# Layer 3's attention: values and sums in one product, sums moved to the value rows, one division

## The chip, the core and the metric

The kernel runs on one core of a Trainium2 chip. The core has TensorE (PE in the profile, matrix products into the PSUM banks; PEld is its loading of weights), VectorE (DVE), ScalarE (ACT), GpSimd (POOL) and SyncE (SP, which issues DMAs). They run side by side, each with its own queue of instructions in order, and wait for one another on semaphores. The metric is the device time of one execution in microseconds, the median of the runs.

## The reference

Four layers run one after the other on x, 8 batches of 100 tokens with 512 features, against a context of 361 rows. Only the last, layer 3, is touched. It has 32 query heads of 16 features and 8 key and value heads, each of which serves four query heads:

```
scores = jnp.einsum('bkgld,bksd->bkgls', q, k) * scale
scores = scores + encoder_attention_mask[:, :, None, :, :]
attn = jax.nn.softmax(scores, axis=-1)
out = jnp.einsum('bkgls,bksd->bkgld', attn, v)
out = out.transpose(0, 3, 1, 2, 4).reshape(b, l, H)
out = out @ Wo + bo
x = out + hidden_state
```

A layer norm ends it. The kernel leaves the exponentials undivided: it computes the products of exponentials and values, the sums of the exponentials, and divides the one by the other afterwards.

## The kernel before, in words

`layer3_attention` is written out by hand as one loop over 256 heads for each engine; the order of the code in the loop is the order of the work. The heads come batch by batch, 32 a batch; this document calls them x = 0 to 31 within a batch. In a batch, the first 16 are those of the even value heads (group e = 0), the other 16 those of the odd ones (e = 1); within a group they go by pair m = 0 to 3 and query head g = 0 to 3.

For one head TensorE makes the scores (L3359, 100 by 363, one of three PSUM banks), VectorE adds the mask, takes the maximum and leaves the shifted scores in SBUF (L3448, a ring of 8), ScalarE takes the exponential (L3411), and four heads later (TURN) TensorE transposes the result in three chunks of 121 (L3367). ScalarE copies the transposed chunks of the even heads (L3418), VectorE those of the odd ones (L3455).

When a group of 16 heads is there, the value products follow (`attend`). `ATTEND` lists the places x at which TensorE inserts a piece: for e = 0 at x = 22, 23, 25, 27, 29, 31 of the same batch, for e = 1 at x = 5 to 10 after 32, so in the next batch's loop, where the key projection at x = 10 follows the last. There are two kinds of piece for each chunk j: part 0 is the value product (L3382) and part 1 the sum product (L3385), which multiplies the same transposed exponentials by a tile of ones and zeros. Either consists of four products, one for each pair m, each on its own 32 of the 128 output partitions: 16 rows for the even head of the pair and 16 for the odd one. The tile of values holds, for each e, the 16 value columns in its half and zeros in the other half, so both groups add up in one bank; the ones are laid out in the same way, so that the sums come out on the very rows of the values they belong to.

From x = 12 on, every second head, VectorE takes a reciprocal of 100 columns of sums (L3435) and multiplies it with the values into `attT` (L3437), four pairs of instructions for the batch before.

In between the next batch is prepared: TensorE projects its keys at x = 10 to 13 (L3082) and its values at x = 17, 18, 19, 20, 24, 26 (L3091); ScalarE copies the keys (x = 15), rounds them (x = 16) and stacks their parts (L3111, every second head from x = 17, and x = 31); VectorE splits off the rests (L3117, x = 20, 22, 24, 26) and copies the values (L3126, x = 27 and 29). GpSimd spreads the queries of a coming batch (L3071) and sums the two parts of the context of the one after (L3061). In the last batch nothing is prepared. Afterwards `layer3_output` multiplies `attT` with Wo (L763, in `project_tokens`).

Of the kernel before, what the change touches and what calls it, by code (L numbers as in the profile page):

```python
# [22 lines left out]
ALU = mybir.AluOpType  # L23
ACT = mybir.ActivationFunctionType
AX = mybir.AxisListType

P = 128
# [3107 lines left out]
def layer3_queries(nc, k, ins, ctx, queries, batch):  # L3135

    with ExitStack() as own:
# [24 lines left out]
        def _(pool):  # L3162
            k.sems.clear_ended(pool)
            for s in range(2):
                pool.memset(batch.values[s][:], 0.0)
                pool.memset(batch.cT[s][:, :, S:N3], 0.0)
                pool.memset(batch.keys[s][:, :, N3:EVEN3].bitcast(F32), 0.0)
                last = pool.memset(batch.mask_add[s][:, S:N3], MASKED)
# [83 lines left out]
def layer3_attention(nc, k, ins, ctx, queries, batch, attT, later):  # L3252
# [9 lines left out]
    SCORES = 3  # L3262
    PIECES = 2 * NT3
# [13 lines left out]
    with ExitStack() as own:  # L3277
# [6 lines left out]

        ones = sb("ones3", [T3, 2, R])
        mask_add, mask_loaded, headed = batch.mask_add, batch.mask_loaded, batch.headed
# [6 lines left out]
        ps_turned = psum_banks(nc, own, "turned3_", 2)  # L3293
        ps_att, ps_sums = psum_banks(nc, own, "att3_", 2)

        ones_ready = sem("ones_ready3")
        scored = sem("scored3")
# [31 lines left out]
        def _(pool):  # L3329
            k.sems.clear_ended(pool)  # L3330
            pool.memset(ones[:, 0, 0:DH3], 1.0)
            pool.memset(ones[:, 0, DH3:R], 0.0)
            pool.memset(ones[:, 1, 0:DH3], 0.0)
            pool.memset(ones[:, 1, DH3:R], 1.0).then_inc(ones_ready, 1)
            for m in range(EARLY3, PAIRS):
# [12 lines left out]
        def _(pe):  # L3348
            pe.wait_ge(ones_ready, 1)

            def scores(h):
# [18 lines left out]

            def attend(b, e, piece):
                j, part = divmod(piece, 2)
                group = 2 * b + e
                if piece == 0:
                    wait_probsT(pe, GROUP * group + GROUP - 1)
                    if e == 0:
                        pe.wait_ge(batch.values_copied, b + 1)
                        if b:
                            pe.wait_ge(att_copied, Q3 * b)
# [7 lines left out]
                if piece == PIECES - 1:  # L3387
                    mm.then_inc(attended, 1)

            for h in range(HEADS + ATTEND[1][-1] + 1 - H3):  # L3390
                if h < HEADS:
# [6 lines left out]
                if b < B and x in ATTEND[0]:  # L3398
                    attend(b, 0, ATTEND[0].index(x))
                if b + 1 < B:  # L3400
                    if 0 <= x - KEYS < KT:
                        batch.project_keys(pe, work, b + 1, x - KEYS)
                    if x in VALUES:
                        batch.project_values(pe, work, b + 1, VALUES.index(x))

        @block.scalar
        def _(act):
            for h in range(HEADS + TURN):
                if h < HEADS:
# [3 lines left out]
                x = h - TURN  # L3413
                if x >= 0 and x % 2 == 0:
# [5 lines left out]
                b, x = divmod(h, H3)  # L3420
                if b + 1 < B:
                    if x == KEYS_COPY:
# [7 lines left out]
        def _(dve):  # L3430
            def copy_attended(b, g):
                if g == 0:
                    dve.wait_ge(attended, 2 * (b + 1))
                columns = slice(g * L, (g + 1) * L)
                dve.reciprocal(inverse[:, columns], ps_sums[:, columns]).then_inc(inverted, 1)  # L3435
                dve.wait_ge(inverted, Q3 * b + g + 1)
                dve.tensor_tensor(attT[:, g, b * L:(b + 1) * L], ps_att[:, columns], inverse[:, columns], ALU.mult  # L3437
                                  ).then_inc(att_copied, 1)

            for h in range(HEADS + DIVIDE + 2 * Q3):  # L3440
                b, x = divmod(h, H3)
# [159 lines left out]
```

## Time and profile before

| | us |
|---|---|
| median of three runs | 3368.26 |
| lowest and highest run | 3365.68, 3368.28 |
| span of the profiled execution | 3377.8 |
| TensorE busy in it | 3059.4 (91%) |
| VectorE, ScalarE, GpSimd busy | 1934.5, 1493.1, 879.2 |
| layer 3's attention, in the profiled execution | from 3003 to 3331 |

A profile shows one execution. Times in it are counted from the start of its span. Busy time of an engine is time in which it works on an instruction; matmuls overlap, so a busy TensorE can still be short of its peak. The clock is the share of TensorE's full clock that was granted: 1.00 is 2.4 GHz and 0.50 is 1.2 GHz. A row of the timeline gives the start, the duration, the engine, the line of the kernel, the operation, the tiles (out<-in) and a count; in brackets stands how long the engine was idle before it and what it waited for. A piece of four products of `attend` appears as 8 records, and a float32 product as two.

### The profile page before, as it was taken

The page shows a single profiled execution, that of the slowest core. Times are in us where ns is not written, and L with a number is a line of the kernel's source. Part 1 is how long each engine was busy: PE and PEld are TensorE (multiplying, and loading weights), DVE is VectorE, ACT ScalarE, POOL GpSimd, SP SyncE. Part 2 cuts the span into 40 slices and gives each one's busy share as a digit, 9 for nine tenths or more (in the row PEclk, how much of TensorE's full clock was granted, in tenths as well). Part 3 has the DMA queues.
Part 4 walks back from the last instruction along what each step waited for, and adds up shares of the span by engine and source line. Part 5 has one row for each costly group of instructions (what it writes and reads, how often), then busy time and mean ns, then how long its engine had stood idle before and what let it go on. Part 6 is the DMA issues. An engine that isn't in the chain of part 4 may idle for free. (4 is left out here: it accounts for less than half of the span.)

```text
span 3377.8 us, 48217 instructions
## 1 busy us (share of the span) xinstructions
PE 3059.4 (91%) x17461; PEld 2582.4 (76%) x17461; DVE 1934.5 (57%) x3934; ACT 1493.1 (44%) x3436; POOL 879.2 (26%) x903
## 2 busy tenths in 40 slices
PE   5999898888879789999999988999999997989997
PEld 4777498575534689989899888998989987955663
DVE  2444533539952666665665775657556555147774
ACT  2444442330121344465544644446544454247771
POOL 0222400326621311141010531105001141055632
PEclk9999999989989899999999999999999998988997
DMA  4131020110010410124110340103301023021110
GB/s 126 66 99 40 26 75 1 49 29 0 0 38 0 135 46 27 46 70 131 36 54 20 93 142 28 54 20 92 118 27 54 20 82 103 1 76 40 59 23 20
DMA packets 131966, 182.78 MB, mean 54 GB/s; under 512 B 17743, under 2 KB 99548, under 8 KB 131740
## 3 DMA queue, kind: packets, MB, share of 16 engines
q1 hardware_dynamic: 119012, 143.96, 13.9%
q0 software_dynamic: 12544, 35.77, 3.4%
q8 instruction: 140, 2.29, 0.3%
q14 instruction: 86, 0.70, 0.1%
q10 hardware_dynamic: 184, 0.05, 0.0%
HBM read 165.88 MB, written 13.86 MB: 53 GB/s over the span
## 5 line engine op out<-in xcount | busy, mean ns | idle before, releaser
L71 PE MATMUL l2a<-l_arena,l_arena 128*128 128x400 f32 (+2 forms) x1856 | 651.9, 351 | 39.5 <-DVE l_arena L2798 16.3
L72 PE MATMUL l2a<-l_arena,l_arena 128*128 128x400 f32 (+2 forms) x1856 | 632.7, 341 | 0.0
L73 PE MATMUL l2a<-l_arena,l_arena 128*128 128x400 f32 (+2 forms) x1856 | 632.5, 341 | 0.0
L71 PEld LDWEIGHTS l2a<-l_arena,l_arena 128*128 128x128 f32 (+1 forms) x1856 | 352.4, 190 | 62.3 <-issue 53.2
L72 PEld LDWEIGHTS l2a<-l_arena,l_arena 128*128 128x128 f32 (+1 forms) x1856 | 353.8, 191 | 2.7
L73 PEld LDWEIGHTS l2a<-l_arena,l_arena 128*128 128x128 f32 (+1 forms) x1856 | 352.6, 190 | 2.0
L2663 ACT ACTIVATE l_arena<-l2a 121x384 fp32r<-121x384 f32 (+1 forms) x208 | 99.7, 480 | 441.9 <-PE l2a L2438 441.9
L2458 PE MATMUL l2a<-l_arena,l_arena 121*128 121x384 f32 (+1 forms) x768 | 279.3, 364 | 3.2 <-DVE l_arena L2864 3.2
L2460 PE MATMUL l2a<-l_arena,l_arena 121*128 121x384 f32 (+1 forms) x768 | 263.9, 344 | 0.0
L2459 PE MATMUL l2a<-l_arena,l_arena 121*128 121x384 f32 (+1 forms) x768 | 263.2, 343 | 0.0
L2313 POOL DMA_DIRECT2D p_dram_layer<-l_arena x128 | 62.7, 495 | 727.1 <-DVE l_arena L2864 725.4
L2842 DVE TENSOR_REDUCE neg_max_layer<-l2a 128x1 f32<-128x362 f32 (+1 forms) x208 | 110.9, 533 | 203.1 <-PE l2a L73 195.9
L3411 ACT ACTIVATE probs<-probs,neg_max 100x363 f32<-100x363 f32 x256 | 151.4, 595 | 92.4 <-DVE neg_max L3448 88.8
L3448 DVE CUSTOM_DVE_ANT_0 probs<-scores,mask 100x363 f32<-100x363 f32 x256 | 134.1, 532 | 81.3 <-PE scores L3359 76.4
L2887 DVE TENSOR_TENSOR l_arena<-Qp_layer,l_arena 128x400 fp32r<-128x400 f32 x256 | 162.1, 694 | 20.9 <-ACT l_arena L2704 19.9
L432 POOL TENSOR_SCALAR probs<-probs,inverse 100x464 f32<-100x464 f32 x128 | 83.6, 653 | 299.8 <-DVE inverse L636 299.7
L3367 PEld LDWEIGHTS turned<-ident,probs 100*121 100x121 f32 x768 | 127.4, 208 | 39.2 <-ACT probs L3411 26.3
L2830 DVE TENSOR_TENSOR l_arena<-Qp_layer,l_arena 128x512 fp32r<-128x512 f32 (+1 forms) x208 | 139.3, 671 | 30.8 <-ACT l_arena L2622 30.8
L3367 PE MATMUL turned<-ident,probs 100*121 100x100 f32 x768 | 136.9, 292 | 19.9 <-ACT probs L3411 13.6
L2458 PEld LDWEIGHTS l2a<-l_arena,l_arena 121*128 121x128 f32 x768 | 144.5, 188 | 6.0 <-DVE l_arena L2864 3.8
L2864 DVE TENSOR_TENSOR l_arena<-l2a,l_arena 121x384 fp32r<-121x384 f32 (+1 forms) x208 | 112.8, 542 | 63.0 <-ACT l_arena L2663 62.9
L2459 PEld LDWEIGHTS l2a<-l_arena,l_arena 121*128 121x128 f32 x768 | 145.0, 189 | 2.2
(441 smaller groups left out, 7012.0 us busy)
## 6 DMA issues: line engine op xcount, KB each, us to landing
l_arena<-in_L_xattn_wq_dram SPq DMA_DIRECT2D x32, 512.0 KB
l_arena<-in_L_xattn_wk_dram SPq DMA_DIRECT2D x32, 512.0 KB
l_arena<-in_L_xattn_wv_dram SPq DMA_DIRECT2D x32, 512.0 KB, 3.6
l_arena<-in_L_xattn_wo_dram SPq DMA_DIRECT2D x64, 256.0 KB, 2.7
l_arena<-ctxT_hi POOLq DMA_DIRECT2D x16, 724.0 KB, 4.5
l_arena<-ctxT_lo POOLq DMA_DIRECT2D x16, 724.0 KB, 6.0
l0mlp_staged<-in_L_xattn_mlp_w_dram SPq DMA_DIRECT2D x16, 512.0 KB, 4.1
l2mlp_staged<-in_L_xattn_w_fc_dram SPq DMA_DIRECT2D x16, 512.0 KB, 4.2
```

The source lines that it names most:

```text
L71: pe.matmul(out, cut_a(a.hi), cut_b(b.hi), start=start, stop=False)
L72: pe.matmul(out, cut_a(a.hi), cut_b(b.lo), start=False, stop=False)
L73: return pe.matmul(out, cut_a(a.lo), cut_b(b.hi), start=False, stop=stop)
L2458: pe.matmul(out, c_hi[s][0:T2, n, rows], probsT.hi[0:T2, n, ring], start=(n == 0), stop=False)
L2459: pe.matmul(out, c_hi[s][0:T2, n, rows], probsT.lo[0:T2, n, ring], start=False, stop=False)
L2460: mm = pe.matmul(out, c_lo[s][0:T2, n, rows], probsT.hi[0:T2, n, ring], start=False, stop=(n == NT2 - 1))
L2830: dve.tensor_tensor(Qt[i % 2].lo[:, :, 0:n], Qp[:, :, c, rows], Qt[i % 2].hi[:, :, 0:n].bitcast(F32), ALU.subtract).then_inc(qt_lo, 1)
L2864: dve.tensor_tensor(probsT.lo[0:T2, :, cols], ps_t[i % 2][0:T2, 0:NT2 * P].rearrange("p (n l) -> p n l", l=P)[:, :, 0:n], probsT.hi[0:T2, ...
L2887: dve.tensor_tensor(u[h % 2].lo[:, t, :].rearrange("p (b q) -> p b q", q=L), head_columns(Qp, h)[:, t], u[h % 2].hi[:, t, :].bitcast(F32). ...
L3367: mm = pe.transpose(ps_turned[h % 2][0:T3, j * L:(j + 1) * L], probs[h % PROBS][:, j * T3:(j + 1) * T3], k.ident[0:L, 0:L])
L3411: act.activation(probs[h % PROBS][:], probs[h % PROBS][:], ACT.Exp, bias=neg_max[:, h % H3:h % H3 + 1], scale=-1.0).then_inc(exped, 1)
L3448: dve.tensor_tensor_reduce(probs[h % PROBS][:], ps_scores[h % SCORES][0:L, 0:N3], mask_add[b % 2][:], -1.0, 3e38, ALU.add, ALU.min, neg_ma ...
```

## The change

The halves of the value tiles that held zeros now hold ones (the memset of `batch.values`). A value product then gives, on 16 of its 32 rows, the values of group e, and on the other 16 the sums of the same group. The two groups can no longer add up in one bank; each has its own (`ps_att[e]`), and the sum products and their bank are gone. `ATTEND` has three places for each group: x = 22, 25, 28, and x = 5, 7, 9 of the next batch.

The sums of group e now stand on the rows of the values of the other group. ScalarE copies each bank to SBUF (`saved_att`), group 0 at x = 30 and group 1 at x = 10 of the next batch, and for group 0 it also makes a copy multiplied by a column that is one on the group's own rows and zero on the others (`masked_att`). At x = 14 TensorE multiplies the saved tiles with two 128 by 128 tiles of zeros and ones (`swap`), which move each sum to the partner's rows; the result goes to bank 0 of `ps_att`. VectorE takes the four reciprocals at x = 15 to 18, joins the values of both groups in one instruction at x = 19 (`combine`) and divides in one instruction at x = 20 (`divide`). At the beginning of the stage GpSimd blanks `swap`, and VectorE fills it from the identity and derives the columns of own rows, before its first head.

```
-                pool.memset(batch.values[s][:], 0.0)
+                pool.memset(batch.values[s][:], 1.0)
...
-    ATTEND = ([22, 23, 25, 27, 29, 31], [2 * GROUP + 5 + i for i in range(PIECES)])
+    ATTEND = ([22, 25, 28], [2 * GROUP + 5, 2 * GROUP + 7, 2 * GROUP + 9])
+    SAVE = (30, 10)
+    SWAP = 14
...
-    DIVIDE = 12
+    DIVIDE = 15
+    COMBINE = DIVIDE + Q3
...
+            for e in range(2):
+                pool.memset(swap[e][:], 0.0).then_inc(blank, 1)
...
                 for m in range(PAIRS):
-                    if part == 0:
-                        pe.matmul(ps_att[R * m:R * (m + 1), 0:Q3 * L], batch.values[b % 2][:, j, m, e, :],
-                                  probsT[group % 2][m][:, j, :], start=(e == 0 and j == 0), stop=(e == 1 and j == NT3 - 1))
-                    else:
-                        mm = pe.matmul(ps_sums[R * m:R * (m + 1), 0:Q3 * L], ones[:, e, :], probsT[group % 2][m][:, j, :],
-                                       start=(e == 0 and j == 0), stop=(e == 1 and j == NT3 - 1))
...
+                    mm = pe.matmul(ps_att[e][R * m:R * (m + 1), 0:Q3 * L], batch.values[b % 2][:, j, m, e, :],
+                                   probsT[group % 2][m][:, j, :], start=(j == 0), stop=(j == NT3 - 1))
...
+            def swap_sums(b):
+                if b == 0:
+                    pe.wait_ge(swap_ready, 2)
+                pe.wait_ge(att_saved, 3 * (b + 1))
+                for e in range(2):
+                    mm = pe.matmul(ps_att[0][:, 0:Q3 * L], swap[e][:].rearrange("p m e d -> p (m e d)"), saved_att[e][:],
+                                   start=(e == 0), stop=(e == 1))
+                mm.then_inc(swapped, 1)
...
+            def save_attended(b, e):
+                act.wait_ge(attended, 2 * b + e + 1)
+                if b:
+                    act.wait_ge(combined, b)
+                src = ps_att[e][:, 0:Q3 * L]
+                act.activation(saved_att[e][:], src, ACT.Copy).then_inc(att_saved, 1)
+                if e == 0:
+                    if b == 0:
+                        act.wait_ge(rows_made, 2)
+                    act.activation(masked_att[:], src, ACT.Copy, scale=own_rows[0][:]).then_inc(att_saved, 1)
...
+                dve.reciprocal(inverse[:, columns], ps_att[0][:, columns]).then_inc(inverted, 1)
...
+                dve.scalar_tensor_tensor(whole_att[:], saved_att[1][:], own_rows[1][:], masked_att[:], ALU.mult, ALU.add
+                                         ).then_inc(combined, 1)
...
+                dve.tensor_tensor(attT[:, :, b * L:(b + 1) * L], whole_att[:].rearrange("p (g l) -> p g l", l=L),
+                                  inverse[:].rearrange("p (g l) -> p g l", l=L), ALU.mult).then_inc(att_copied, 1)
...
+            dve.wait_ge(blank, 2)
+            for e in range(2):
+                dve.tensor_copy(swap[e][:, :, e, :], halves[:, :, 1 - e, :]).then_inc(swap_ready, 1)
+            for e in range(2):
+                dve.wait_ge(swap_ready, 2 - e)
+                dve.tensor_reduce(own_rows[e][:], swap[1 - e][:].rearrange("p m e d -> p (m e d)"), AX.X, ALU.add
+                                  ).then_inc(rows_made, 1)
...
-                if b and x - DIVIDE in range(0, 2 * Q3, 2):
-                    copy_attended(b - 1, (x - DIVIDE) // 2)
+                if b and x - DIVIDE in range(Q3):
+                    invert_sums(b - 1, x - DIVIDE)
+                if b and x == COMBINE:
+                    combine(b - 1)
+                if b and x == COMBINE + 1:
+                    divide(b - 1)
```

## Rows read from the trace of the kernel before

**Rows 1.** The page's first line: the span.

```profile
span 3377.8 us, 48217 instructions
```

**Rows 2.** Windows, two middle batches: stretch, length, busy per engine (instructions), clock, DMA.

```profile
3136.85:3173.78 36.93, 34.01 (x261) 22.16 (x257) 28.80 (x98) 27.94 (x59) 21.39 (x14) 1.00 0.14 45
3211.14:3248.42 37.28, 35.20 (x260) 23.79 (x256) 29.11 (x98) 28.04 (x59) 21.40 (x14) 0.95 0.29 50
```

**Rows 3.** Windows, one batch by stretches; busy in order PE, PEld, DVE, ACT, POOL.

```profile
3136.85:3150.49 13.64, 11.62 (x76) 9.14 (x72) 12.18 (x38) 10.05 (x23) 8.62 (x5) 1.00 0.00 0
3150.49:3161.33 10.84, 10.84 (x93) 6.44 (x92) 9.09 (x34) 9.26 (x20) 0.95 (x1) 1.00 0.01 2
3161.33:3165.72 4.39, 3.48 (x28) 2.91 (x24) 3.36 (x13) 3.94 (x10) 4.16 (x4) 1.00 0.80 245
3165.72:3173.78 8.06, 8.06 (x70) 3.66 (x69) 4.17 (x15) 4.70 (x10) 7.67 (x6) 1.00 0.19 70
```

**Rows 4.** Windows around changes of the clock (third figure from the end).

```profile
3018.00:3023.00 5.00, 5.00 (x23) 3.91 (x22) 2.67 (x9) 2.10 (x4) 4.76 (x4) 0.71 0.81 278
3041.00:3059.00 18.00, 18.00 (x85) 10.63 (x86) 9.43 (x35) 10.18 (x22) 13.86 (x10) 0.53 0.28 90
3178.00:3180.50 2.50, 1.86 (x13) 1.31 (x11) 2.47 (x8) 1.73 (x4) 2.37 (x2) 1.00 0.00 0
3180.50:3183.00 2.50, 2.19 (x11) 2.03 (x11) 2.44 (x9) 2.46 (x6) 2.28 (x1) 0.66 0.00 0
3290.50:3323.00 32.50, 31.09 (x140) 18.86 (x144) 15.68 (x50) 13.48 (x28) 0.00 (x0) 0.50 0.00 1
```

**Rows 5.** Timeline of TensorE at full clock: start, duration, engine, line, operation, tiles.

```profile
3022.85 0.39 PE L3359 MATMUL scores<-keys,q_heads 96*100 96x364 f32 x1
...
3023.32 0.39 PE L3359 MATMUL scores<-keys,q_heads 96*100 96x364 f32 x1
...
3137.29 0.61 PE L3359 MATMUL scores<-keys,q_heads 96*100 96x364 f32 x1
...
3138.39 0.61 PE L3359 MATMUL scores<-keys,q_heads 96*100 96x364 f32 x1
...
3167.17 0.88 PE L3385 MATMUL att<-probsT,ones 121*32 121x400 f32 x8
...
3168.62 0.88 PE L3382 MATMUL att<-probsT,values 121*32 121x400 f32 x8
```

**Rows 6.** Timeline of TensorE at half clock, in the last batch.

```profile
3308.11 1.56 PE L3385 MATMUL att<-probsT,ones 121*32 121x400 f32 x8
3309.60 0.62 PE L3359 MATMUL scores<-keys,q_heads 96*100 96x364 f32 x1
...
3310.50 0.61 PE L3359 MATMUL scores<-keys,q_heads 96*100 96x364 f32 x1
```

**Rows 7.** Timeline of TensorE: float32 products of 128x128 by 400 columns.

```profile
2992.26 8.23 PE L3186 MATMUL l3q_ps<-xT,Wq_grouped 128*128 128x400 f32 x24
```

**Rows 8.** Groups by line: tiles, shapes, count | busy us, mean ns | idle before.

```profile
L3224 DVE SCALAR_TENSOR_TENSOR queries_lo<-l3q_ps,params,queries_hi 128x400 fp32r<-128x400 f32 x8 | 5.1, 634 | 22.2 <-ACT queries_hi L3202 22.2
L3202 ACT ACTIVATE queries_hi<-l3q_ps,params 128x400 fp32r<-128x400 f32 x8 | 4.8, 594 | 23.2 <-PE l3q_ps L3186 23.2
```

**Rows 9.** Timeline of VectorE: the first reciprocal of a batch and the next maximum.

```profile
3139.50 0.78 DVE L3435 RECIPROCAL inverse<-att 128x100 f32<-128x100 f32 x1
...
3140.49 0.53 DVE L3448 CUSTOM_DVE_ANT_0 probs<-scores,mask 100x363 f32<-100x363 f32 x1
```

**Rows 10.** Timeline of TensorE: the first key projection of the stage.

```profile
3016.16 1.58 PE L3082 MATMUL work<-cT,Wk 128*128 128x363 f32 x2 [3.93 <-POOL cT L3061]
```

**Rows 11.** Timeline of all engines in the first batch, around the key split (L3117).

```profile
3036.14 3.26 POOL L3061 TENSOR_TENSOR cT<-cT_hi,cT_lo 128x1444 f32<-128x1444 f32 x1
...
3036.68 3.12 DVE L3117 TENSOR_TENSOR keys<-keysT,keys_hi 32x363 fp32r<-32x363 f32 x1
...
3040.90 0.53 PE L3367 MATMUL turned<-ident,probs 100*121 100x100 f32 x3 [2.00 <-DVE probsT L3455]
```

More of the change, by code:

```diff
@@ L3283, in sem @@
             return k.sems.take(name)
-        ones = sb("ones3", [T3, 2, R])
+        swap = [sb(f"swap3_{e}", [P, PAIRS, 2, DH3]) for e in range(2)]
+        own_rows = [sb(f"own_rows3_{e}", [P, 1]) for e in range(2)]
+        saved_att = [sb(f"saved_att3_{e}", [P, Q3 * L]) for e in range(2)]
+        masked_att = sb("masked_att3", [P, Q3 * L])
+        whole_att = sb("whole_att3", [P, Q3 * L])
         mask_add, mask_loaded, headed = batch.mask_add, batch.mask_loaded, batch.headed
@@ L3293, in layer3_attention @@
         ps_turned = psum_banks(nc, own, "turned3_", 2)
-        ps_att, ps_sums = psum_banks(nc, own, "att3_", 2)
-        ones_ready = sem("ones_ready3")
+        ps_att = psum_banks(nc, own, "att3_", 2)
+        blank, swap_ready = sem("swap_blank3"), sem("swap_ready3")
+        rows_made = sem("own_rows_made3")
+        att_saved = sem("att_saved3")
+        swapped = sem("swapped3")
+        combined = sem("combined3")
         scored = sem("scored3")
@@ L3330, in _ @@
             k.sems.clear_ended(pool)
[L3331 to L3334, printed above, removed]
+            for e in range(2):
+                pool.memset(swap[e][:], 0.0).then_inc(blank, 1)
             for m in range(EARLY3, PAIRS):
@@ L3348, in _ @@
         def _(pe):
-            pe.wait_ge(ones_ready, 1)
             def scores(h):
@@ L3369, in turn, with attend @@
                 mm.then_inc(turned, 1)
-            def attend(b, e, piece):
-                j, part = divmod(piece, 2)
+            def attend(b, e, j):
                 group = 2 * b + e
-                if piece == 0:
+                if j == 0:
                     wait_probsT(pe, GROUP * group + GROUP - 1)
@@ L3399, in _ @@
                     attend(b, 0, ATTEND[0].index(x))
+                if b and x == SWAP:
+                    swap_sums(b - 1)
                 if b + 1 < B:
@@ L3407, in _ @@
         def _(act):
-            for h in range(HEADS + TURN):
+            def save_attended(b, e):
[8 more added lines that the diff above has]
+                    act.activation(masked_att[:], src, ACT.Copy, scale=own_rows[0][:]).then_inc(att_saved, 1)
+            for h in range(HEADS + SAVE[1] + 1):
                 if h < HEADS:
@@ L3413, in _ @@
                 x = h - TURN
-                if x >= 0 and x % 2 == 0:
+                if 0 <= x < HEADS and x % 2 == 0:
                     act.wait_ge(turned, x + 1)
@@ L3420, in _ @@
                 b, x = divmod(h, H3)
+                if b < B and x == SAVE[0]:
+                    save_attended(b, 0)
+                if b and x == SAVE[1]:
+                    save_attended(b - 1, 1)
                 if b + 1 < B:
@@ L3430, in _, with invert_sums, combine, divide @@
         def _(dve):
-            def copy_attended(b, g):
+            def invert_sums(b, g):
                 if g == 0:
-                    dve.wait_ge(attended, 2 * (b + 1))
+                    dve.wait_ge(swapped, b + 1)
+                    if b:
+                        dve.wait_ge(att_copied, b)
                 columns = slice(g * L, (g + 1) * L)
[L3435 to L3440, printed above, removed]
+                dve.reciprocal(inverse[:, columns], ps_att[0][:, columns]).then_inc(inverted, 1)
+            def combine(b):
+                dve.wait_ge(att_saved, 3 * (b + 1))
+                if b:
+                    dve.wait_ge(att_copied, b)
+                dve.scalar_tensor_tensor(whole_att[:], saved_att[1][:], own_rows[1][:], masked_att[:], ALU.mult, ALU.add
+                                         ).then_inc(combined, 1)
+            def divide(b):
+                dve.wait_ge(combined, b + 1)
+                dve.wait_ge(inverted, Q3 * (b + 1))
+                dve.tensor_tensor(attT[:, :, b * L:(b + 1) * L], whole_att[:].rearrange("p (g l) -> p g l", l=L),
+                                  inverse[:].rearrange("p (g l) -> p g l", l=L), ALU.mult).then_inc(att_copied, 1)
+            halves = k.ident[:].rearrange("p (m e d) -> p m e d", m=PAIRS, e=2)
+            dve.wait_ge(blank, 2)
[5 more added lines that the diff above has]
+                                  ).then_inc(rows_made, 1)
+            dve.wait_ge(rows_made, 2)
+            for h in range(HEADS + COMBINE + 2):
                 b, x = divmod(h, H3)
```

9 lines of the change are left out of this document (5 added, 4 removed).

## The prediction

> **What bounds the kernel now.** I read the page first for the size of the thing: the profiled execution spans 3377.8 us [rows 1], 9.5 us (0.3%) more than the median of the runs, 3368.3. I work out a difference on the profiled execution and take it off the median. The attention of layer 3 is a tenth of the span; 0.2% of the kernel, 6.7 us, is about the least that a measurement of it can tell from no change.
>
> Then the stage by batches, from one batch's first key projection to the next one's [rows 2]: 36.93 us for a batch at full clock, of which TensorE is busy 34.01, VectorE 28.80, ScalarE 27.94. Three of the six middle batches are like this one, and three like the other row, 37.3 us with a mean clock of 0.95; the mean of the six is 37.1. So TensorE comes first, but the two others are at three quarters, and work taken from TensorE pays only until one of them ends last.
>
> Where in a batch that happens is the next thing to read. I call the heads of a batch x = 0 to 31, in the order of the loop. The windows by stretch [rows 3] fall into two sorts. In x = 22 to 31 and x = 5 to 9 (second and fourth row), where the value and the sum products sit, TensorE is busy without a break. In x = 10 to 21 (first) VectorE is busy 12.18 of 13.64 and TensorE waits for it; in x = 0 to 4 (third) ScalarE is busy 3.94 of 4.39. Only the first sort can pay for products that are taken away.
>
> The last view is the clock. It fell to 0.5 after a stretch in which TensorE was busy 1.86 of 2.50 us, with no long gap; it stayed at 0.5 for 32.5 us in the last batch, and for most of 18 us in the first [rows 4]. That is the second thing that this change moves.
>
> **What is removed.** Six sum products a batch: three chunks for each of two groups, each of four products in four column strips. At full clock a head that carries a product takes TensorE 1.45 us, from a sum product to the next value product, and a bare head 0.47, from score to score [rows 5]; so a removed product gives back up to 0.98. At the lower clock a product is 1.49 us and a bare head 0.90 [rows 6].
>
> **What is added.** (1) Two products of 128x128 by 400 columns a batch at x = 14, four records: 24 such records take 8.23 us [rows 7], so 1.37 us, in a place where TensorE isn't the last. (2) On ScalarE two copies of 128x400 at x = 30 and one at x = 10; the nearest row is 0.594 us [rows 8], so 1.2 and 0.6 us at most; I take 1.0 and 0.5, as neighbours overlap a little. (3) On VectorE the four reciprocals stay (0.78 each); four divisions go, and one combining and one dividing instruction of 128x400 come, 0.634 each by the nearest row [rows 8]. A reciprocal with its division takes 0.99 us from start to start [rows 9], so 3.96 a batch before, and after it 4 x 0.78 + 2 x 0.63 = 4.4 at most, or about 4.0 if they overlap as the others do; I take no change. (4) At the start VectorE builds the 0/1 tiles before its first head, four small instructions: 1 to 1.5 us alone, and up to 6 if each must wait out one of GpSimd's that run beside them. TensorE stands idle 3.93 us at the first key projection, where it waits for GpSimd's sum of the context [rows 10], so 3.9 us of that are covered. I take 0, and +2 for the other end. Ones in place of zeros in a memset cost nothing. Nor do the new waits: ScalarE's copies at x = 30 and x = 10 and VectorE's reciprocal at x = 15 each follow, on their own queue, a head whose score TensorE issued after the products that they wait for. If that cover were gone, VectorE's maxima and ScalarE's exponentials would stand behind them.
>
> **What moves.** The reciprocals start at x = 15 and no longer at x = 12, and stand in four heads in a row. Before, the first began 2.65 us after the stretch [rows 3, 9]. Now four heads with a key projection (1.10 each, [rows 5]), a bare head and the 0/1 products come first, and then the next maximum, about 1.0: 4.4 + 0.47 + 1.37 + 1.0 = 7.2. By then VectorE has served three heads more, at 0.67 each (3.36 us for five heads, [rows 3]), 2.0. So its backlog ends 7.2 - 2.65 - 2.0 = 2.6 us later, and VectorE goes into x = 22 to 31 as the last one.
>
> **The batch at full clock.** x = 22 to 31: TensorE loses 3 x 0.98 of 10.84 and has 7.9; VectorE has 9.1 [rows 3]; ScalarE 9.26 and the two copies, 10.3. Both stretches together, led by VectorE: 24.48 + 2.6 - (10.84 - 9.1) = 25.3. x = 0 to 4: ScalarE still has the copies of x = 30 before it, and the value product at x = 5 needs its last transposed copy, so 4.39 becomes about 4.3. x = 5 to 9: TensorE goes from 8.06 to 8.06 - 3 x 0.98 = 5.1 and ScalarE has 4.70, so here the whole gain arrives. Sum: 25.3 + 4.3 + 5.1 = 34.7 us, 2.4 below the mean of 37.1.
>
> **The clock.** Between the value product at x = 28 and that at x = 5 TensorE now has nothing but bare heads, at ScalarE's pace: in x = 29 to 4 eight heads in some 7.5 us, with the two copies in the middle. By [rows 3] (3.48 us for five heads) TensorE is busy 0.70 a head, so 5.6 of 7.5, three quarters, and less around the copies. That is what stood before the fall in [rows 4]. I expect a fall there in about four of the six middle batches. Its price: in x = 5 to 9 three heads with a product at 2.39 instead of 1.45 and two bare ones at 0.90 instead of 0.47 [rows 5, 6], +3.7; then key projections, during which the clock came back in the first batch, with a mean of 0.71 over 5 us [rows 4]: at most three heads at twice the price, +1 each. I take +4.5 in all. A batch with the fall takes 39.2, 2.1 more than now; four with it and two without give 4 x 2.1 - 2 x 2.4 = +3.6 us.
>
> The Trainium skill speaks to this in "TensorE: Matmul & The Clock Gate", section "Why this matters for your kernels": it names idle gaps between bursts of matmuls as what drops the clock. By that rule nothing would fall here, since no gap is long, and the sum would be that of the first rival. [Rows 4] speak against it: that fall had no such gap before it.
>
> **First batch.** VectorE's split of keys took 3.12 us, since it began 0.54 us after GpSimd's sum of the context and ended just behind it; TensorE stopped for 2.00 us [rows 11], and the 18 us after that ran at clock 0.53 [rows 4], the work of 9.5 us at full clock, so 8.5 were lost. With one sum product gone ahead of it, VectorE gets to the split about half a microsecond earlier, just ahead of GpSimd or just behind: even odds. Without the stall: 2 + 8.5 back, less a fall at x = 0 to 9 (4.5), and 2.4 as elsewhere, -8.4. With it: two sum products at 1.49 and four at 0.98, -6.9. I take -8, between -5 and -13.
>
> **Last batch and end.** It ran at 0.5 from 3290.5 to 3323 [rows 4], and I leave it so: three sum products in between at 1.49 and three at the end at 0.98 to 1.49, -7.5. Then, with nothing beside it, the new chain: one copy 0.6, the 0/1 products 1.37 (2.6 at the lower clock), four reciprocals 3.1, combining and dividing 1.3, in all 6.4 to 7.6 against 3.96, with the hand-overs up to +4. Net -3.5, between -5 and 0.
>
> **Sum:** +3.6 - 8 - 3.5 = -8, so 3360 us.
>
> **Rivals.** (1) The clock stays up in the middle batches: 6 x -2.4 = -14.5, first batch -13 (no later fall), last -3.5: -31, 3337 us. For it: in x = 0 to 4 TensorE is busy 3.48 of 4.39 now, and the batches at full clock show no fall there; against it: the bare stretch becomes longer and emptier. (2) Slower: the clock falls in every middle batch and comes back only after three key projections: 34.7 + 3.7 + 3 = 41.4, +4.3 each, +26; first batch -5, last -3: +18, 3386 us. It decides from a batch time of about 39 us on, where the six take back what the first and the last give. For it: the 32.5 us at 0.5 in the last batch, of which TensorE was busy 31.09 [rows 4] without the clock returning. Against it: the key projections, during which it did return. (3) The gain doesn't arrive: VectorE or ScalarE ends last in x = 5 to 9 too, the middle batches stay at 37, only the first and the last give something and the start takes some back: -3, 3365 us.
>
> **How the numbers follow.** Forecast 0.45 (3352 to 3370), rival 1 0.23, rival 2 0.20, rival 3 0.12. Faster by over 0.2% (below 3361.5): rival 1 and two thirds of the forecast, 0.53. Slower by over 0.2% (above 3375): rival 2, 0.20. Between: 0.27. The range runs from rival 1 to the lower part of rival 2, 3337 to 3382.
>
> **What would show it.** A middle batch of 34 to 35 us where its clock is 1.00 and of 38 to 40 where it isn't; the clock falling between x = 29 and x = 5 and no longer at x = 12 to 18; VectorE without idle time from x = 15 to 31; in the first batch a key split of half a microsecond, or of three. I am wrong in the size if the middle batches keep their clock, and in the sign if the key projections don't give it back.

## The result, and the profile after

The changed kernel takes 3407.7 us in the median (3401.1 to 3413.1), beside 3367.0 (3365.3 to 3368.3) for the kernel before on the same chip: a ratio of 1.011, interval 1.0092 to 1.0129. It is slower by some 40 us; 3360 was forecast, and the range ended at 3382. The profiled execution's page begins:

```profile
span 3411.2 us, 47564 instructions
```

It is 33.4 us longer than that of before [rows 1]. From key projection to key projection, as in the prediction, these are:

| part | before | after | difference | forecast |
|---|---|---|---|---|
| up to the first key projection | 3016.16 | 3015.61 | -0.6 | 0 |
| first batch, to the second one | 46.87 | 44.15 | -2.7 | -8 |
| five middle batches | 185.39 | 218.72 | +33.3 | |
| the sixth, to the score of x = 10 of the last | 35.84 | 41.13 | +5.3 | six: +3.6 |
| last batch, from that score to the output projection | 46.85 | 44.92 | -1.9 | -3.5 |

So the middle batches are the case. Two of them in windows (columns as in [rows 2]: busy time per engine, granted clock, DMA), first whole, then the second of the two by the four stretches of [rows 3]:

```profile
3104.28:3148.74 44.46, 40.18 (x214) 28.30 (x213) 29.41 (x97) 29.61 (x61) 21.42 (x14) 0.73 0.11 38
3193.14:3235.27 42.13, 36.31 (x213) 25.53 (x213) 29.14 (x97) 29.41 (x61) 21.42 (x14) 0.82 0.12 40
...
3193.14:3208.45 15.31, 13.21 (x77) 10.08 (x76) 11.63 (x35) 10.44 (x22) 5.07 (x3) 0.96 0.00 0
3208.45:3218.13 9.68, 8.61 (x70) 5.80 (x69) 8.57 (x33) 8.65 (x18) 0.00 (x0) 1.00 0.01 3
3218.13:3225.80 7.67, 5.02 (x27) 4.40 (x26) 4.94 (x19) 6.65 (x15) 7.35 (x5) 0.73 0.62 212
3225.80:3235.27 9.47, 9.47 (x45) 5.25 (x45) 3.99 (x14) 3.66 (x8) 9.00 (x7) 0.50 0.01 2
```

Each has 47 records of TensorE fewer than the batch beside it in [rows 2], and yet TensorE is busy for 40.18 and 36.31 us, where it was 34.01 and 35.20. The clock column tells why: 0.73 and 0.82, and 0.50 through the whole of x = 5 to 9, the stretch that was to give the gain. Next, windows around the two falls of the clock in the first of these batches, the late one (ahead of it and in it), then the early one:

```profile
3128.00:3133.00 5.00, 3.55 (x27) 2.18 (x25) 4.59 (x20) 4.49 (x11) 1.40 (x1) 0.99 0.01 2
3133.00:3150.00 17.00, 16.26 (x70) 10.92 (x71) 7.84 (x27) 10.02 (x22) 16.14 (x12) 0.50 0.29 97
...
3117.00:3119.50 2.50, 1.65 (x14) 1.43 (x13) 2.44 (x7) 1.81 (x4) 0.00 (x0) 0.96 0.00 0
3119.50:3126.00 6.50, 6.50 (x35) 4.24 (x34) 4.63 (x15) 4.69 (x10) 0.00 (x0) 0.50 0.00 0
```

The late fall, at x = 30, came in all six middle batches, 27 to 29 us after the key projection, and lasted 17.1 us, until just behind the start of the next key projection (20.5 in the sixth, which no key projection follows); the early one, at x = 21, came in three of them. And here is what stands at the late fall (timeline: start, duration, engine, line, operation; in brackets the idle time ahead and what ended it):

```profile
3132.79 0.49 ACT L3427 ACTIVATE saved_att<-att 128x400 f32<-128x400 f32 x1
3132.99 0.90 PE L3373 MATMUL turned<-ident,probs 100*121 100x100 f32 x3 [1.00 <-ACT probs L3436]
3133.17 0.60 ACT L3431 ACTIVATE masked_att<-att,own_rows 128x400 f32<-128x400 f32 x1
...
3135.81 0.90 PE L3373 MATMUL turned<-ident,probs 100*121 100x100 f32 x3 [0.74 <-ACT probs L3436]
```

TensorE waits for ScalarE's exponentials, and the two new copies are in ScalarE's queue among them. In the first batch the collision of [rows 11] is there again, 0.54 us apart as before:

```profile
3035.58 3.25 POOL L3061 TENSOR_TENSOR cT<-cT_hi,cT_lo 128x1444 f32<-128x1444 f32 x1
...
3036.12 3.10 DVE L3117 TENSOR_TENSOR keys<-keysT,keys_hi 32x363 fp32r<-32x363 f32 x1
...
3040.33 0.53 PE L3373 MATMUL turned<-ident,probs 100*121 100x100 f32 x3 [1.52 <-DVE probsT L3505]
```

At the end, the last value products at half clock, then the new chain:

```profile
3353.97 4.23 PE L3388 MATMUL att<-probsT,values 121*32 121x400 f32 x24 [0.61 <-issue]
...
3358.25 0.50 ACT L3427 ACTIVATE saved_att<-att 128x400 f32<-128x400 f32 x1 [5.04 <-PE att L3388]
...
3360.46 2.69 DVE L3466 RECIPROCAL inverse<-att 128x100 f32<-128x100 f32 x4 [6.59 <-PE att L3398]
...
3364.53 2.35 PE L763 MATMUL l3o_ps<-Wo,attT 128*100 128x512 f32 x3 [4.11 <-PEq L3279]
```

### The profile page after: what moved, and what is told of

The parts are those of the page before. It is cut to its first block and busy times, and to the rows that moved or that the text cites. A ratio compares the mean times of both kernels' runs of the same rounds, so it can differ in the third digit from the quotient of the medians.

```text
span 3411.2 us, 47564 instructions
## 1 busy us (share of the span) xinstructions
PE 3075.6 (90%) x17109; PEld 2607.9 (76%) x17109; DVE 1941.4 (57%) x3922; ACT 1504.1 (44%) x3460; POOL 879.8 (26%) x901
## 5 line engine op out<-in xcount | busy, mean ns | idle before, releaser
L3373 PEld LDWEIGHTS turned<-ident,probs 100*121 100x121 f32 x768 | 153.9, 247 | 61.5 <-ACT probs L3436 48.5
L3373 PE MATMUL turned<-ident,probs 100*121 100x100 f32 x768 | 160.9, 332 | 37.3 <-ACT probs L3436 29.9
```

The lines of the kernel that those rows point to most:

```text
L3373: mm = pe.transpose(ps_turned[h % 2][0:T3, j * L:(j + 1) * L], probs[h % PROBS][:, j * T3:(j + 1) * T3], k.ident[0:L, 0:L])
```

## The experiments

Two theories stood against each other. **Clock:** the loss is TensorE at half clock, since its bare heads leave it too idle. **Order:** the new copies, the 0/1 products and the later reciprocals lengthen the chain, and the clock only follows. The instrument of most runs is a filler: a product of the identity by itself, never read, that gives TensorE something to do in a bare head.

**e1: the changed kernel with fillers in its bare heads.**

```
+    FILL = (0, 1, 2, 3, 4, 15, 16, 17, 18, 19, 20, 21, 23, 26, 27, 29, 30, 31)
 def turn(h):
+    for _ in range(fill_of(h + TURN)):
+        pe.matmul(ps_turned[h % 2][:, NT3 * L:NT3 * L + P], k.ident[:], k.ident[:], start=True, stop=True)
     pe.wait_ge(exped, h + 1)
```

> The changed kernel, with one extra product of 128x128 by 128 columns (0.2 us at full clock, result unused, into spare columns of the bank for the transposes) put ahead of the transposes of the heads that carry nothing else: x = 0 to 4, 15 to 21, 23, 26, 27, 29 to 31, every head of the last batch from x = 10 on, and the first ten heads of the stage. All other work is as in the changed kernel. Clock theory (the 40 us come from TensorE at half clock in 24 of each middle batch's 44 us, because bare heads leave it too idle): the clock stays at 1.00 in the middle batches, they take 35 to 36 us instead of 42 to 44.5, and the time is 3340 to 3360 us although TensorE does more. Order theory (the later reciprocals, ScalarE's copies and the 0/1 products make the chain of a batch longer, and the clock only follows): the middle batches stay above 40 us, and the time is 3400 us or more.

Measured: 3368.8 us, ratio to before 0.9996 (0.9979 to 1.0014). Nearly 40 us are back, by nothing but added work. A filler took 0.38 us at full clock, not the 0.2 expected. Windows of a batch without a fall by stretches, then of one of the two that still had the whole late fall (the other is the sixth):

```profile
3174.25:3189.00 14.75, 13.84 (x93) 11.33 (x91) 11.92 (x35) 10.32 (x22) 10.27 (x6) 1.00 0.01 1
3189.00:3199.18 10.18, 9.76 (x82) 7.12 (x81) 9.18 (x35) 8.96 (x19) 0.22 (x1) 1.00 0.00 2
3199.18:3205.44 6.26, 4.59 (x37) 4.00 (x35) 4.19 (x16) 5.58 (x13) 5.95 (x5) 1.00 0.72 235
3205.44:3210.64 5.20, 5.20 (x46) 3.05 (x45) 3.63 (x14) 4.08 (x9) 4.96 (x4) 1.00 0.09 33
...
3055.68:3098.57 42.89, 39.91 (x250) 29.86 (x249) 29.65 (x97) 29.32 (x61) 27.47 (x18) 0.83 0.12 39
```

36.4 us at full clock and 42.9 with the fall, in one kernel: the fall alone is 6.5 us up to the next key projection. The time lies between the two expectations, 8.8 us above the upper end of the clock theory's, since the fillers didn't hold the clock in every batch. The clock theory holds for the sign. What is left of order is that 36.4 isn't 34.7.

**e2: the kernel before without five of its six sum products a batch.**

```
-    mm = pe.matmul(ps_sums[...], ones[:, e, :], probsT[...], start=(e == 0 and j == 0), stop=...)
+    elif e == 0 and j == 0: pe.matmul(ps_sums[...], ones[:, e, :], flat[:], start=True, stop=True)
```

> The kernel before without its sum products: five of six pieces a batch are left out, and the sixth (x = 23) multiplies a tile of ones, so that the division has a constant divisor and the result is not a softmax. Nothing of what the change adds is there: no copies, no 0/1 products, reciprocals at x = 12 as before. Clock theory: taking products away is enough to let the clock fall in x = 29 to 9; the middle batches take 37 to 42 us and the time is 3365 to 3395 us, not faster than before although TensorE has some 5 us a batch less to do. Order theory: pure relief for TensorE, the middle batches take 33 to 34.5 us and the time is 3335 to 3350 us.

Measured: 0.9997 (0.9982 to 1.0012). Less work and nothing else, and no gain. Windows ahead of a fall, in it, and of the whole batch, which ends before the clock is back:

```profile
3079.40:3084.40 5.00, 3.39 (x24) 2.84 (x24) 3.78 (x15) 4.90 (x11) 4.02 (x3) 1.00 0.43 124
3084.40:3098.10 13.70, 13.59 (x59) 8.53 (x59) 6.22 (x22) 6.07 (x13) 12.99 (x10) 0.50 0.20 74
3055.80:3095.80 40.00, 36.73 (x218) 25.83 (x217) 29.37 (x99) 28.17 (x58) 21.21 (x14) 0.80 0.13 42
```

From key projection to key projection it takes 34.5 to 35.4 us in three cases and 39.2 to 40.0 in the other three, so removing the sums is enough to bring the late fall; copies and 0/1 products aren't needed for it. But one of the three long cases is the first batch, which falls to half clock in the kernel before too [rows 4]; of the six middle batches only two have it here, where the changed kernel has it in all six. In this run the last value product of the group stands at x = 29 and not at x = 28, so the bare stretch is a head shorter; no run shows whether that is the difference.

**e3: the kernel before with its reciprocals and divisions at x = 15 to 18.**

```
-    DIVIDE = 12
+    DIVIDE = 15        # one head after the other, not every second
```

> The kernel before with one thing moved: reciprocals and divisions at x = 15 to 18, in four heads in a row, instead of x = 12, 14, 16, 18. Clock theory: sum products and with them the activity of TensorE stay, only the place of the fall in x = 12 to 21 can move; the middle batches take 36.9 to 39 us, the time is 3367 to 3380 us. Order theory: VectorE's backlog ends 2.6 us later in each batch, which costs about that in every batch even at full clock: 3380 to 3390 us.

Measured: 1.0041 (1.0021 to 1.0061). The batches from the second on take 40.8 to 41.0 us, each with a fall of 6.8 us at x = 20. In this kernel the reciprocals' place is enough to bring the early fall. The time, 3387.0 us, is in the order theory's range and above the clock theory's, but the clock doesn't stay full: how much of the 4 us a batch is the fall and how much a longer chain, this run doesn't separate. Windows of a batch and of the moment of its fall:

```profile
3098.82:3139.72 40.90, 36.64 (x260) 23.71 (x257) 29.10 (x98) 28.06 (x59) 21.42 (x14) 0.92 0.13 41
...
3112.00:3114.50 2.50, 1.57 (x11) 0.88 (x11) 2.03 (x7) 2.45 (x6) 0.00 (x0) 0.66 0.02 7
```

**e4: the kernel before with three more copies on ScalarE, at x = 10 and x = 30.**

```
+    copies = {10: (0,), 30: (1, 2)}.get(x, ()) if h < HEADS else ()
+    for i in copies: act.activation(spare[:, i, :], <128x400 from SBUF>, ACT.Copy)
```

> The kernel before with ScalarE's three copies of 128x400 a batch added, at x = 10 and twice at x = 30 (from a tile in SBUF into a spare one). Clock theory: 0.5 and 1.0 us of ScalarE a batch, partly hidden; the clock stays up in x = 0 to 4, since the sum products on either side are still there: 3367 to 3375 us. Order theory: ScalarE ends last in x = 22 to 4 and each batch becomes 1 to 1.6 us longer: 3376 to 3385 us.

Measured: 1.0064 (1.0041 to 1.0088). Windows of the batch with a late fall, of one of the four without, and of x = 0 to 4 in that:

```profile
3066.52:3111.55 45.03, 41.44 (x261) 25.54 (x257) 29.24 (x98) 30.12 (x64) 22.96 (x14) 0.81 0.11 37
3111.55:3149.29 37.74, 34.02 (x260) 22.16 (x257) 28.81 (x98) 28.29 (x59) 14.47 (x10) 1.00 0.14 44
...
3136.03:3141.23 5.20, 3.50 (x28) 2.92 (x24) 3.36 (x13) 4.78 (x12) 4.96 (x4) 1.00 0.82 259
```

At full clock the copies cost 0.8 us a batch, all of it in x = 0 to 4, which goes from 4.39 [rows 3] to 5.20. That is order's share. Of the six middle batches one got a late fall as well, at the place where the changed kernel has it; the kernel before shows none there in its profile. One case doesn't show that the copies brought it. The time, 3395.1 us, is above both expectations: six times 0.8 and one fall (45.03 beside 37.74) make some 12 of the 24 us, and the rest is open.

**f1: the kernel before with the fillers.** The edit of e1 at x = 0 to 4, 15 to 21, 26 and 30.

> The kernel before, with one product of the 128x128 identity by itself ahead of the transposes in its bare heads (x = 0 to 4, 15 to 21, 26, 30; the whole last batch from x = 10 on; the first batch below x = 10). The result of the fillers is never read. Clock theory: what the fillers give depends on how much half-clock time there is to take away. The kernel before has three falls of 3.4 us in the middle batches, 17 us in the first batch and 34 us in the last; the middle batches go to 36.9 or stay there, the last batch gains some 10 us: 3355 to 3362 us. Order theory: TensorE ends last in x = 22 to 31 and x = 5 to 9 and has spare time in the other stretches, so the fillers change nothing that sets the end: 3366 to 3375 us.

Measured: 3365.5 us, 0.9989 (0.9973 to 1.0005): the same as before. The first batch falls from 46.9 to 38.5 us and the last one has 6.8 us at half clock, but each middle batch at full clock pays 0.8 for the fillers (37.72). The two profiled executions differ by 11.0 us (3366.8 and 3377.8) and the medians by 3.9 only: the profiled execution of before is one of its longer ones. A middle batch by stretches:

```profile
3131.07:3144.69 13.62, 12.87 (x90) 10.73 (x86) 12.16 (x38) 10.03 (x23) 8.27 (x5) 1.00 0.00 0
3144.69:3155.98 11.29, 11.29 (x98) 6.89 (x97) 9.27 (x34) 9.50 (x20) 0.96 (x1) 1.00 0.01 2
3155.98:3160.74 4.76, 4.48 (x39) 4.03 (x35) 3.62 (x13) 3.91 (x9) 4.52 (x4) 1.00 0.83 260
3160.74:3168.79 8.05, 8.05 (x70) 3.65 (x69) 4.22 (x15) 4.61 (x10) 7.66 (x6) 1.00 0.14 50
```

**f2: the changed kernel with its three copies at x = 10, 11 and 12 of the next batch.**

```
-    SAVE = (30, 10)
+    SAVE = (10, 11, 12)      # saved e=0, masked e=0, saved e=1
```

> The changed kernel with ScalarE's three copies moved out of the stretch of bare heads: at x = 10, 11 and 12 of the next batch and no longer at x = 30 and x = 10. What is computed stays the same. In the changed kernel these copies stand ahead of the exponentials for which TensorE waits at x = 30 to 4. If they made TensorE too idle there (copies theory), the falls of the clock 28 us after each key projection go away and a batch takes 35 to 37 us: 3345 to 3370 us. If the missing sum products did it (as in the kernel before without its sums, where falls came in the same place in three batches), the falls stay in at least half of the middle batches, and a batch takes 39 to 43 us: 3380 to 3400 us.

Measured: 1.008 (1.0057 to 1.0104), 41.0 us in each of five middle batches, with a fall at x = 30 in each. Windows of a batch and of the 5 us ahead of its fall, and TensorE's waits there (timeline):

```profile
3094.58:3135.62 41.04, 36.10 (x215) 25.40 (x213) 29.16 (x97) 29.22 (x61) 21.46 (x14) 0.83 0.12 41
3118.00:3123.00 5.00, 3.01 (x23) 2.36 (x21) 4.44 (x18) 4.79 (x11) 3.35 (x3) 1.00 0.25 65
```

```profile
3120.88 0.53 PE L3373 MATMUL turned<-ident,probs 100*121 100x100 f32 x3 [1.00 <-ACT probs L3441]
...
3122.82 0.76 PE L3373 MATMUL turned<-ident,probs 100*121 100x100 f32 x3 [0.78 <-ACT probs L3441]
```

Without the copies TensorE still waits for the exponentials, 1.00 and 0.78, and the clock still falls: the copies theory falls, as e2 said. The early fall is gone from every batch, though the reciprocals stand at x = 15 to 18 as in the changed kernel, and though TensorE waits ahead of that place as it does there. Its last wait before the place: in the changed kernel in a batch that has the early fall, in one that hasn't, and in f2:

```profile
3119.18 0.81 PE L3373 MATMUL turned<-ident,probs 100*121 100x100 f32 x3 [0.85 <-ACT probs L3436]
...
3207.99 0.53 PE L3373 MATMUL turned<-ident,probs 100*121 100x100 f32 x3 [0.86 <-ACT probs L3436]
...
3109.36 0.53 PE L3373 MATMUL turned<-ident,probs 100*121 100x100 f32 x3 [0.85 <-ACT probs L3441]
```

**f3: f2 and the fillers of e1; h3: the same once more.**

> The changed kernel with the copies at x = 10, 11 and 12 and with the fillers of the run e1 (one in each bare head of x = 0 to 4, 15 to 21, 23, 26, 27, 29 to 31). At full clock a middle batch with the fillers took 36.4 us, of which x = 0 to 4 took 5.65 where the kernel before has 3.72. If ScalarE's copies are that difference, x = 0 to 4 falls to about 4 us and a batch at full clock to 34.7: 3350 to 3360 us where few falls are left. If instead the removed reciprocals' place or VectorE sets the batch (x = 10 to 21 grows by what x = 0 to 4 loses), the batch stays at 36 to 36.5: 3362 to 3370 us.

> The run f3 once more, beside the two others on the same chip: 3350 us, a middle batch of 35.6 us and no fall of the clock in the middle batches, if its result was not an accident of the clock; 3360 us or more with falls in some batches if it was.

Measured: 3350.4 us, 0.994 (0.992 to 0.996), and 3350.5 us, 0.9934 (0.9912 to 0.9956): faster than the kernel before, by 0.6%. The time is as expected, the batch is not: it lies between the 34.7 and the 36 us of the two cases. No fall in a middle batch; 35.62 us each, both times:

```profile
3156.32:3171.07 14.75, 13.84 (x93) 11.32 (x91) 11.92 (x35) 11.04 (x24) 10.98 (x7) 1.00 0.00 1
3171.07:3181.25 10.18, 9.76 (x81) 7.12 (x81) 9.18 (x35) 8.96 (x19) 0.22 (x1) 1.00 0.01 2
3181.25:3186.75 5.50, 4.71 (x38) 4.03 (x36) 4.27 (x16) 4.91 (x11) 5.26 (x4) 1.00 0.68 203
3186.75:3191.94 5.19, 5.19 (x45) 3.04 (x45) 3.62 (x14) 3.98 (x9) 4.95 (x4) 1.00 0.28 101
```

Against e1 only the third row differs, 5.50 for 6.26: that is the copies' place. In x = 10 to 21 ScalarE takes them up without a change (14.75).

**f4: the changed kernel with fillers at x = 26, 27, 29 to 31 and 0 to 4 alone.**

> The changed kernel with the fillers only in x = 26, 27, 29 to 31 and 0 to 4 and none in x = 15 to 21, and none extra in the first and the last batch. It tells whether the fall 15 us after the key projection (x about 21, in three of six middle batches, 6.8 us) is an event of its own or follows from the late one. Its own: it stays, now in up to six batches, and they take 38.5 to 39 us: 3375 to 3385 us. A consequence (the batch that began at half clock stands differently): it goes too, and the batches take 36.4 us: 3360 to 3370 us.

Measured: 3369.8 us, 0.9999 (0.9979 to 1.0018). The first batch and the five after it: 36.1, 36.3, 39.4, 42.8, 39.3 and 38.6 us. The early fall in the third (at 3103.4 us, 6.8 long) follows a batch without any (36.3); so it is an event of its own and doesn't need a late fall before it. But it came in two of the six, not in all, and a late fall came in two in spite of the fillers (17.1 and 3.4 us): the time lies in the second expectation's range, but the batches fit neither.

**h1: f3 with the reciprocals at x = 15, 17, 19 and 20.**

```
-    DIVIDE = 15
-    COMBINE = DIVIDE + Q3
+    DIVIDE = (15, 17, 19, 20)
+    COMBINE = DIVIDE[-1] + 1
```

> The run f3 (changed kernel, copies at x = 10 to 12, fillers) with the four reciprocals at x = 15, 17, 19 and 20 in place of 15 to 18, the combination at x = 21 and the division at x = 22. Forecast of the prediction: four reciprocals in a row put VectorE behind by 2.6 us and it goes into x = 22 to 31 as the last one. If so, spreading them gives part of that back, and a batch falls from 35.6 to 34.5 or 35.0 us: 3342 to 3347 us. If the place within x = 15 to 20 doesn't matter (VectorE has the same work in the stretch either way), the batch stays at 35.6 us: 3349 to 3352 us.

Measured: 0.9944 (0.9922 to 0.9965), no better than h3 beside it (0.9934). A batch takes 36.06: x = 10 to 21 falls from 14.75 to 14.23, and x = 22 to 31 grows from 10.18 to 11.02. The backlog moves; it doesn't shrink.

**h2: e2 with the fillers**, the relief alone at full clock.

> The run e2 (the kernel before without five of its six sum products a batch; the sixth multiplies a constant, so the values are not divided by their sums and the output isn't the layer's) with fillers in its bare heads, x = 0 to 4, 15 to 21, 26, 27, 30 and 31. It is the relief alone, at full clock. If falls of the clock took the gain of e2 back, no middle batch has one here, and a batch takes 34.5 to 35 us beside 37.7 for the kernel before with fillers: 3340 to 3348 us. If the gain never reached the end (VectorE or ScalarE ends last), a batch stays at 36.5 us or more though the clock is full: 3358 us or more.

Measured: 3340.8 us, 0.9908 (0.9882 to 0.9935). No fall in a middle batch, 34.35 us:

```profile
3121.78:3135.33 13.55, 12.79 (x89) 10.64 (x87) 12.62 (x40) 10.46 (x23) 11.21 (x7) 1.00 0.00 1
3135.33:3145.64 10.31, 10.26 (x86) 6.91 (x85) 8.47 (x32) 8.67 (x18) 0.22 (x1) 1.00 0.00 1
3145.64:3150.95 5.31, 4.72 (x38) 4.04 (x36) 4.26 (x16) 4.72 (x11) 5.08 (x4) 1.00 0.68 210
3150.95:3156.14 5.19, 5.19 (x46) 3.04 (x45) 3.62 (x14) 3.96 (x9) 4.96 (x4) 1.00 0.28 101
```

e2 and h2 differ by the fillers alone, and by 27 us (3368.0 and 3340.8): the gain from the removed sums was there, and the clock had taken it.

**i1: f3 with two transposes of the identity as a filler.**

```
-    for _ in range(fill_of(h + TURN)): pe.matmul(..., k.ident[:], k.ident[:], start=True, stop=True)
+    for _ in range(2 * fill_of(h + TURN)): pe.transpose(..., k.ident[:], k.ident[:])
```

> The run f3 (changed kernel, copies at x = 10 to 12) with another kind of filler: in place of the one product of the identity (0.38 us), two transposes of the identity, the operation that the bare heads already hold three of. The fillers are again never read. If what the clock follows is the time in which TensorE is busy, whatever it does, the transposes hold it as the products did: no fall in the middle batches, 35.6 us a batch, 3348 to 3356 us. If transposes don't count, the busy time that I read from the windows is not what the clock follows, and the falls come back in all middle batches as in the run f2, 41 us a batch or more: 3385 to 3400 us. The Trainium skill has a sentence on that in "TensorE: Matmul & The Clock Gate", section "Part 4: PE-mode transpose": by it a transpose doesn't count as busy the same way.

Measured: 3353.9 us, 0.9945 (0.9926 to 0.9964), middle batches of 35.5 us at full clock. A window of one of them:

```profile
3152.65:3188.18 35.53, 33.20 (x251) 25.08 (x249) 28.96 (x97) 28.93 (x61) 21.42 (x14) 1.00 0.14 47
```

In this kernel transposes hold the clock as products do; the Trainium skill's sentence in "TensorE: Matmul & The Clock Gate", section "Part 4: PE-mode transpose", doesn't agree with this run.

**A middle batch at full clock, by stretches**, from the windows above (the last row is not at full clock: its mean is 0.82):

| | x = 10-21 | 22-31 | 0-4 | 5-9 | sum |
|---|---|---|---|---|---|
| before [rows 3] | 13.64 | 10.84 | 4.39 | 8.06 | 36.93 |
| f1, before and fillers | 13.62 | 11.29 | 4.76 | 8.05 | 37.72 |
| h2, no sums, fillers | 13.55 | 10.31 | 5.31 | 5.19 | 34.36 |
| f3, changed, copies later, fillers | 14.75 | 10.18 | 5.50 | 5.19 | 35.62 |
| e1, changed, fillers | 14.75 | 10.18 | 6.26 | 5.20 | 36.39 |
| changed, one late fall | 15.31 | 9.68 | 7.67 | 9.47 | 42.13 |

## Why the prediction was wrong

**The step that failed** is the one on the clock. The prediction gave the six middle batches +3.6 us, as the balance of a fall in four of them at +4.5 each and a gain of 2.4 in all six; they measured +33.3 and +5.3 (table of the result), with a fall in every one at a higher price and a second, early one in three. The smaller error is in the batch at full clock.

**What bounds the kernel: right.** Only the stretches in which TensorE had no break paid: h2 against f1 gives 2.86 us in x = 5 to 9 and 0.98 in x = 22 to 31, 0.07 in x = 10 to 21, and x = 0 to 4 takes 0.55 back, where TensorE waits for ScalarE's copies of the transposed chunks for 0.6 us and did so for 0.3 in f1.

**The batch at full clock: right but for one term, which was too small.** Forecast 25.3 for x = 10 to 31 and 5.1 for x = 5 to 9; e1 has 14.75 + 10.18 = 24.9 and 5.20. The term that was mis-sized is "4.39 becomes about 4.3" for x = 0 to 4: it is 6.26. The parts: 0.37 the fillers (f1 against before), 0.55 the longer wait there once the sums are gone (h2 against f1), 0.19 the rest of the change (f3 against h2), 0.76 the copies at x = 30 (e1 against f3; e4 says 0.81). I had costed the copies by their duration and then let them vanish, in a stretch of which I had written myself that ScalarE is busy 3.94 of 4.39. At full clock, each kernel with fillers in its bare heads, the change is worth 1.3 us a batch, and 2.1 with the copies elsewhere; 2.4 was forecast.

**The backlog of VectorE: right in kind, too large in size.** The moved reciprocals and 0/1 products add 1.2 us to x = 10 to 21 (f3 against h2), less than the 2.6 forecast. They take back what x = 22 to 31 gains: the two stretches together have 24.93 in f3 and 24.91 in f1. Spreading the reciprocals doesn't help (h1).

**The clock: the step that decided the sign.** The place was right (x = 29 to 5) and so was the mechanism, bare heads at ScalarE's pace: with work put into them 38.9 us come back (e1), and without the copies the falls stay (f2). Wrong were three sizes. *How often:* "about four of the six"; it was six. Why six and not the two of e2, no run shows. *The price:* "+4.5 in all"; against e1 the batch with one fall has +4.27 in x = 5 to 9, where I had 3.7, and +1.41 in x = 0 to 4, where I had nothing, then +0.56 and -0.50, in all 5.7. *How many sorts:* the forecast has one fall a batch. The early one, in three batches, costs 44.46 - 42.13 = 2.3. In the kernel before, the reciprocals in a row at x = 15 are enough to bring it (e3); I had that delay in the sum as 2.6 us of VectorE and didn't ask what the clock makes of it. But in the changed kernel they don't settle it: the waits ahead of that place are the same in batches with and without the early fall, and in f2, where no batch has it. What decides is open. Per middle batch this accounts for what was missed: the five take 43.7 in the mean and were forecast at 37.7 (four at 39.2, two at 34.7). The difference of 6.0 is the base, 1.7; the falls in the two other batches, a third of 4.5, 1.5; their price, 1.2; the early falls, three fifths of 2.3, 1.4; and 0.2 from one batch of 43.2 us, in which x = 10 to 21 is 1.1 longer than in the batch before it (16.43 beside 15.31). That is the clock again: it came back only 3.5 us behind the start of this batch's key projection, where 1.2 to 1.4 us is the rule, and the 2.2 us more at half clock are 1.1 us of work at full clock:

```profile
3235.27:3240.00 4.73, 4.73 (x18) 3.31 (x17) 1.77 (x7) 2.24 (x5) 4.52 (x3) 0.63 0.00 0
```

The base holds the fillers' own cost (0.8 in the kernel before), so the border between the base and the price is uncertain by that much.

The second rival was the nearest: "falls in every middle batch", at 41.4 us. Its other half, that the clock returns only after three key projections, isn't what happened: in four cases of five it came back 1.2 to 1.4 us behind the start of the first one. The loss lay ahead of it, in 17 us at half clock. What I had against this rival, that the clock comes back during the key projections, held here too, and too late to matter.

**The rule of the Trainium skill** that stood for the first rival ("TensorE: Matmul & The Clock Gate", section "Why this matters for your kernels", idle gaps between bursts) didn't decide: the longest idle time of TensorE in the 5 us ahead of a late fall was 1.00 us in the changed kernel, and the clock fell six times in six. The same page has another section, "A second HAM failure mode: psum-queue depth-cycling", on a kernel in which small idle times between groups of matmuls made the clock go back and forth. These traces show the like, falls with no idle time above 1.00 us ahead of them, though here TensorE waits for ScalarE's exponentials; that section would have raised the second rival's chance.

**First batch and end.** The key split stood 0.54 us behind GpSimd's sum, as before. The half microsecond that VectorE was to gain ahead of it didn't come: counted from the first key projection the split began after 20.51 us, and after 20.52 in the kernel before. So the even odds rested on a gain that didn't come; the stall was one of the two outcomes named. With it 6.9 was still forecast, and 2.7 came: the batch fell to half clock at 3040.8 for 20.5 us, 3.4 us longer than before, which is 1.7 us of work at full clock; the rest is open. The new chain at the end took nearly what was forecast: from the last value product's end (3358.20) to the output projection 6.3 us, beside 6.4 to 7.6; of the whole last part 1.9 us came, where 3.5 was forecast. The start cost nothing.

**The chances.** 0.20 for slower was too little. From [rows 4] I knew a fall that needs no gap and 31.09 us of busy time that didn't bring the clock back, and I still put the return of the clock where it suited the sum.

## What to carry over

Before work is taken from TensorE, ask what it does in the stretch where the work was: if it then waits for another engine in every step, price the stretch, and all that follows until the clock is back, at the half clock as well, for the saving is worth nothing there (e2, h2). A product that nobody reads, 0.38 us in each bare head, gave back nearly 40 us in the changed kernel; in the kernel before, whose middle batches mostly kept their clock, it gained nothing clear of noise (f1). And an instruction put on the queue of the engine that ends last in its stretch costs most of its duration, however small it looks in the whole: the two copies at x = 30 (0.49 and 0.60 us) cost 0.8 us a batch there and nothing at x = 10 to 12.

## What the runs showed of the hardware

TensorE at 1.2 GHz and almost always busy didn't get its 2.4 GHz back by that: 16.26 of 17.00 us busy in the changed kernel, 13.59 of 13.70 in e2, at 0.50 all the time. And the busy time just ahead doesn't alone tell a fall: the 5 us ahead of the falls in the changed kernel, e2 and f2 had 3.55, 3.39 and 3.01 us of it, and x = 0 to 4 in e4, with 3.50 of 5.20 us, had no fall behind it. What begins and what ends the half clock is left open here. That transposes hold the clock in these bare heads as products do (i1 beside f3) is the other thing I hadn't known.
